# Attention schedule on TensorE: side work directly behind its slot's scores, values one slot later in runs of two or three, side work spread over the head

## The edit

The order of TensorE in a slot becomes scores, piece, values. The values no longer have fixed slots: `value_slots` walks the slots and places up to three chunks in a slot without a piece; in a slot with a piece none, or two once the values are four or more chunks behind; never a chunk later than n = g-2, and the first chunk of a block not before three slots after the last of the block before. `xy_out` on VectorE follows the slot of the block's last values. In the table the projections of the next pair start at `PACE[kt]` (0, 16, 32, 48, 64, then steps of 12.5 slots, to 201) in place of 14*kt (to 210), row sums start at 8n+12 in place of 8n+9, a piece goes to an odd slot only if its deadline is more than `SLACK` = 5 slots past, and of the two slots kept free of pieces in each 64 one is left. `row_sums` has one more wait, on `p_done`.

```diff
--- before.py
+++ after.py
@@ -25,6 +25,8 @@
 NQU = HP * NQT
 NR = 24
 NXB = 3
+PACE = [16 * kt if kt < 4 else 64 + 25 * (kt - 4) // 2 for kt in range(16)]
+SLACK = 5
 SWAP = [i + 1 if i % 2 == 0 else i - 1 for i in range(32)]
 
 
@@ -65,7 +67,7 @@
         out = []
         for i in range(WIN // 8):
             n = p * 32 + i
-            out.append((("sum", n), 1, 8 * n + 9, 8 * n + 12, []))
+            out.append((("sum", n), 1, 8 * n + 12, 8 * n + 14, []))
         for q in range(NQT):
             t = p * NQT + q
             e = 64 * (t + 1)
@@ -79,7 +81,7 @@
         if p + 1 < HP:
             for kt in range(KT):
                 n = (p + 1) * KT + kt
-                b = w + 14 * kt
+                b = w + PACE[kt]
                 out.append((("K", n), 2, b, b + 4, [(("V", n - 1), 1)]))
                 back = ("K", n)
                 if kt < NQT:
@@ -90,7 +92,7 @@
                 out.append((("V", n), 2, b, b + 13, [(back, 1)]))
             for g in range(4):
                 n = (p + 1) * KT + 4 * g + 3
-                b = w + 14 * (4 * g + 3)
+                b = w + PACE[4 * g + 3]
                 out.append((("nK", 4 * (p + 1) + g), 1, b, b + 14 if g < 3 else b + 8,
                             [(("K", n), 6)]))
             out.append((("qb", p + 1), 1, w + 8, w + 60, []))
@@ -113,7 +115,7 @@
         left = 0
         g = 0
         while todo or left:
-            if g % 64 in (4, 5) and g > 8 and g < NCH:
+            if g % 64 == 5 and g > 8 and g < NCH:
                 g += 1
                 continue
             if left:
@@ -129,16 +131,16 @@
                         continue
                     if all(k in self.done and self.done[k] + dl <= g for k, dl in t[4]):
                         best = t
-                if best is not None and (g % 2 == 0 or best[3] < g or g >= NCH):
+                if best is not None and (g % 2 == 0 or best[3] + SLACK < g or g >= NCH):
                     todo.remove(best)
                     self.number(best[0])
                     self.at[g] = (best[0], 0, best[1])
                     if best[1] > 1:
                         begun, left = best, best[1] - 1
                         g += 1
-                        if g % 2 == 1 and best[3] >= g:
+                        if g % 2 == 1 and best[3] + SLACK >= g:
                             g += 1
-                        while g % 64 in (4, 5) and 8 < g < NCH:
+                        while g % 64 == 5 and 8 < g < NCH:
                             g += 1
                         continue
                     self.done[best[0]] = g
@@ -146,21 +148,39 @@
         self.end = g
 
 
-def value_slots():
+def value_slots(plan):
+
+
 
     at = {}
-    for t in range(NQU):
-        for c in range(KC):
-            g = 64 * t + (4 if c < 2 else 5 if c < 4 else c + 2)
-            at.setdefault(g, []).append(64 * t + c)
-    return at
+    last = {}
+    n = 0
+    g = 0
+    while n < NCH:
+        room = 3
+        if g in plan.at and g < NCH:
+            room = 0 if g - 2 - n < 4 else 2
+        while room and n < NCH and n <= g - 2:
+            if n % KC == 0 and n > 0 and g < last[n // KC - 1] + 3:
+                break
+            at.setdefault(g, []).append(n)
+            if n % KC == KC - 1:
+                last[n // KC] = g
+            assert g < n + NR - 8
+            n += 1
+            room -= 1
+        g += 1
+    for (kind, i), done in plan.done.items():
+        if kind == "T1":
+            assert done > last[i] + 1
+    return at, last
 
 
 def build_program():
     nc = bass.Bass("TRN2", target_bir_lowering=False)
     plan = Plan()
     use, done = plan.use, plan.done
-    vat = value_slots()
+    vat, vlast = value_slots(plan)
     END = plan.end + 2
     NUSE = plan.count
 
@@ -480,6 +500,7 @@
 
             def row_sums(n):
                 g = ps_g[use["sum", n] % 2]
+                pe.wait_ge(p_done, 8 * n + 8)
                 for j in range(4):
                     for odd in range(2):
                         c = (8 * n + 2 * j + odd) % NR
@@ -622,10 +643,10 @@
             for g in range(END):
                 if g < NCH:
                     scores(g)
+                if g in plan.at:
+                    piece(*plan.at[g])
                 for n in vat.get(g, ()):
                     values(n)
-                if g in plan.at:
-                    piece(*plan.at[g])
 
         @blk.scalar
         def _(act):
@@ -963,10 +984,11 @@
                     negate(0)
             neg_at = {done["gT", p] + 5: p for p in range(1, HP)}
             rows_at = {done["bS", 4 * p + 3] + 5: p for p in range(HP)}
+            xy_at = {g: t for t, g in vlast.items()}
             row_at = done["bV", 4 * HP - 1] + 17
             for g in range(END):
-                if g % 64 == 1 and g > 1 and g // 64 <= NQU:
-                    xy_out(g // 64 - 1)
+                if g in xy_at:
+                    xy_out(xy_at[g])
                 if g in neg_at:
                     negate(neg_at[g])
                 if g in rows_at:
```

## What the kernel has to compute

```python
def reference(x):                      # x: (2, 8192, 1024), 16 heads of 64
    # attention: q, k, v = x @ Wq + bq, x @ Wk + bk, x @ Wv + bv
    # rotary embedding on q and k (interleaved pairs)
    scores = einsum('bhqd,bhkd->bhqk', q, k) / sqrt(64)
    ctx = einsum('bhqk,bhkd->bhqd', softmax(scores), v)
    x = layernorm(x + ctx)
    # feed-forward with the row before: xr, xk mix x and x_prev by mu_r, mu_k
    r = sigmoid(xr @ W_r.T)
    out = r * (square(relu(xk @ W_k.T)) @ W_v.T)
    return layernorm(x + out)
```

## Where the time went without the edit

| | |
|---|---|
| time, median of 3 runs | 2789.89 us (2789.5 to 2792.29) |
| time of the profiled execution | 2793.56 us |
| its span, slowest core / all cores | 2792.0 us / 2775.9 to 2792.0 us |
| mean granted TensorE clock, by core | 0.968 to 0.972 |
| busy TensorE matmul (PE) | 2344.2 us (84%) |
| busy ScalarE (ACT) | 2329.0 us (83%) |
| busy VectorE (DVE) | 1044.1 us (37%) |
| busy GpSimd (POOL) | 263.0 us (9%) |
| chain that ended last, by engine | PE 46%, ACT 25%, issue 13%, DVE 7% |

### One profiled run, no edit

One profiled execution on the slowest core, in us unless ns is written; L12 is line 12 of the kernel. 1 busy time (PEld: TensorE's weight loads), 2 busy tenths in 40 slices (PEclk: granted clock), 3 DMA queues, 4 the chain that ended last, 5 costly groups with the idle time before them and its releaser, 6 DMA issues.

```text
span 2792.0 us, 73853 instructions; the slowest of 8 cores (2775.9 to 2792.0 us)
## 1 busy us (share of the span) xinstructions
PE 2344.2 (84%) x28696; PEld 1093.9 (39%) x28696; DVE 1044.1 (37%) x2190; ACT 2329.0 (83%) x2314; POOL 263.0 (9%) x267
## 2 busy tenths in 40 slices
PE   4679998999899989998999899989998777726777
PEld 2434443444344434443444344434444333313333
DVE  4534333433343325332533253324333111136665
ACT  3569999999999999999899989999999999933444
POOL 1111100100010001000100010001000000004220
PEclk9989999999999999999999999999999999967889
DMA  9977661222122212221222222211220500040201
GB/s 273 307 148 163 148 170 48 82 81 99 55 96 81 94 42 100 83 98 54 81 100 81 73 74 87 100 62 62 100 81 24 95 6 5 5 154 31 91 31 61
DMA packets 66562, 252.98 MB, mean 91 GB/s; under 512 B 7092, under 2 KB 23732, under 8 KB 47414
## 3 DMA queue, kind: packets, MB, share of 16 engines
q1 hardware_dynamic: 62342, 218.89, 23.0%
q0 software_dynamic: 3888, 29.36, 6.4%
HBM read 244.03 MB, written 33.56 MB: 99 GB/s over the span
## 4 chain that ended last, share of the span: by engine, by line
PE 46%; ACT 25%; issue 13%; DVE 7%; DMA 3%; DVEq 3%; ACTq 1%; SPq 1%; POOL 0%; POOLq 0%
ACT pt L671 23%; PE ps_s L589 15%; PE ps_g L410 7%; PE ps_x L608 7%; PE ps_g L488 6%; PE ps_g L422 6%; DMA pt<-xT 2%; DVE xk_sb L1277 1%; PE ps_g L435 1%; PE ps_m L1101 1%; PE ps_g L530 1%; DVE xr_sb L1274 1%; PE ps_g L453 1%; DVE rk L749 1%; DVE y_sb L1297 1%
## 5 line engine op out<-in xcount | busy, mean ns | idle before, releaser
L671 ACT ACTIVATE pt<-ps_s,mhat 128x1024 bf16<-128x1024 f32 x2048 | 2131.8, 1116 | 167.6 <-PE ps_s L589 160.1
L589 PE MATMUL ps_s<-qT,kT 64*64 64x512 bf16 x8192 | 839.6, 396 | 226.6 <-ACT pt L671 204.6
L608 PE MATMUL ps_x<-pt,v_sb 64*64 64x512 bf16 x4096 | 793.8, 376 | 14.7 <-DVE ctxT L864 11.5
L608 PE MATMUL ps_y<-pt,v_sb 64*64 64x512 bf16 x4096 | 769.3, 377 | 0.0
L589 PEld LDWEIGHTS ps_s<-qT,kT 64*64 64x64 bf16 x8192 | 263.2, 103 | 867.7 <-issue 830.3
L843 DVE TENSOR_TENSOR ssum<-ps_g,ssum 128x512 f32<-128x512 f32 x224 | 154.9, 691 | 510.3 <-PE ps_g L488 503.9
L410 PE MATMUL ps_g<-xt,w_sb 128*128 128x512 bf16 x1024 | 271.7, 392 | 61.1 <-ACT xt L660 50.2
L701 POOL TENSOR_TENSOR ksq<-kT 128x512 bf16<-128x512 bf16 x128 | 132.8, 1038 | 1760.5 <-DVE kT L754 1728.2
L422 PE MATMUL ps_g<-w_sb,xt 128*128 128x128 bf16 x4096 | 272.1, 220 | 7.9 <-DVE kpre L769 6.6
L488 PE MATMUL ps_g<-pt,ones_sb 128*32 128x512 bf16 x4096 | 268.9, 383 | 3.0 <-DVE sbf L870 3.0
L608 PEld LDWEIGHTS ps_x<-pt,v_sb 64*64 64x64 bf16 x4096 | 253.4, 104 | 42.4 <-issue 23.2
(11 more groups left out here) (138 smaller groups left out, 1471.2 us busy)
## 6 DMA issues: line engine op xcount, KB each, us to landing
xt<-xT_spill SPq DMA_DIRECT2D x96, 1024.0 KB, 5.2
pt<-xT SPq DMA_DIRECT2D x16, 2048.0 KB, 15.7
cs_sb<-cs SPq DMA_DIRECT2D x128, 256.0 KB, 3.0
xt<-xT POOLq DMA_DIRECT2D x16, 1024.0 KB, 13.5
xT_spill<-xt SPq DMA_DIRECT2D x16, 1024.0 KB, 8.9
ctx_spill<-ctxn SPq DMA_DIRECT2D x32, 256.0 KB, 2.3
xo<-x_own SPq DMA_DIRECT2D x4, 2048.0 KB, 9.3
out<-y_sb SPq DMA_DIRECT2D x16, 512.0 KB, 2.9
```

Of the source, the lines that this page charges most:

```text
L589: r = pe.matmul(ps_s[n % 2][half * 64:half * 64 + 64, h * 512:(h + 1) * 512], kT[p % 2][h * 64:h * 64 + 64, c * 128 + half * 64:c * 128 + ...
L608: r = pe.matmul(acc[h * 64:h * 64 + 64, :], v_sb[p % 2][half * 64:half * 64 + 64, c * 128 + h * 64:c * 128 + h * 64 + 64], pt[half * 64:ha ...
L671: act.activation(pt[:, g % NR * 1024:(g % NR + 1) * 1024], ps_s[g % 2][:, :], AF.Exp, bias=mhat[:, g // WIN:g // WIN + 1], scale=0.125).th ...
```

## Forecast, written ahead of the run

The prediction took ScalarE's back-to-back exponentials in the attention as the bound, with only 160.1 us of waits for scores to win. About 112 us would go: 2790 - 112 = 2678 us, range 2645 to 2735 us.

## Timing with the edit

Faster: a run takes 4.0% less time than it did.

The changed kernel is faster: the ratio of its time to that of the kernel before is 0.9597 (95% interval 0.9578 to 0.9616), which on 2789.69 us is about 2677 us, 112 us less. That core had a granted clock of 0.969 and a span of 2654.2 us, beside 0.972 and 2779.4 us of core 0 of the kernel before: 125.2 us apart.

A forecast was written before the change was run, and what follows sets the result against it.

The forecast's parts named there:

- The cause that it named: TensorE in attention: values and side work both separate scores from the next, 1.55 us; moving values out gives about 1.34 us.
- the wait that it let nearly vanish: ScalarE's exponential after a slot with side work, 0.21 us late; the shorter gap would remove nearly all of that.
- the neighbouring side work that it called rare: Attention: side work in neighbouring slots costs 0.41 us each; the table's new pace and slack make such neighbours rare.
- its pace of an exponential: ScalarE in attention: four back-to-back exponentials take 4.13 us, about 1.03 us each.
- the loop: Attention, two slots: 0.2 us to scores, 1.34 gap, 0.53 to exponential; 2.07 us against 2.06 for two exponentials.
- the prediction's first step: Attention: values leave the gap behind scores of a slot with side work, 1.55 to 1.34 us; the wait nearly vanishes.
- 45 to 50 us of the 160.1 us: ScalarE's waits for scores that stay: value catch-up, late side work in odd slots, Q projections, head-pair starts.
- The floor of 2630 us: Whole kernel: only ScalarE's waits for scores can be won, so about 2790 - 160 = 2630 us.
- the 112 us forecast: ScalarE's waits for scores in attention: about 112 us of 160.1 go, nearly all on the path.

## Review

### Why the prediction was right

The forecast was 2678 us with a range of 2645 to 2735 us; the time is about 2677 us. The cause that it named is the main one. That the two numbers agree to 1 us is in part luck, since three of its steps missed: the wait that it let nearly vanish was about halved, the neighbouring side work that it called rare was not, and its pace of an exponential was too slow.

**The cause.** It is the place of the value matmuls: moved out of the gap behind the scores of a slot with side work, they give 87 of the 112 us by themselves. The prediction said that values and side work together stood between the scores of a slot with side work and the next scores, 1.55 us, and that the exponentials had to wait because the loop was then too long: from the end of the exponential that frees a PSUM tile to the scores, over the gap to the next scores, to the exponential that reads them. With the values moved to the slot without side work the gap measured 1.29 to 1.34 us (1.34 was forecast), and the waits of the exponentials fell on core 0 from 149.5 us in 473 waits to 47.0 us in 141. With the moved values alone, on the old table of side work, the kernel was 87 us faster (ratio 0.9688, 0.9592 to 0.9785); with the values moved the wrong way, into the slots that have side work, the gap grew to 1.80 us, the waits to 277.6 us and the time to 2908.8 us. TensorE was not simply too full: in the changed kernel it sat idle for 150.0 us before scores on core 0, 147.0 us of it until an exponential had freed the tile. The same runs of two or three values were in both, so it is their side of the next scores that counts.

The start times of the exponentials, laid beside the table of side work, tell where the time is lost. Each entry is the sum over slots of the time between the starts of two exponentials less 1.005 us, the pace of one that waits for nothing (worked out below), on core 0 of each profiled execution; in brackets the number of pieces of side work.

| kernel | behind a piece standing alone | behind a piece with one in the slot before or after | other slots | sum |
|---|---|---|---|---|
| before | 102.4 us (659) | 119.0 us (283) | 14.2 us | 235.6 us |
| before, with the new table alone | 135.5 us (760) | 79.6 us (182) | 5.5 us | 220.6 us |
| values moved, table of before | 59.3 us (659) | 76.6 us (283) | 14.1 us | 150.1 us |
| changed | 56.9 us (760) | 51.2 us (182) | 7.4 us | 115.5 us |

On the same table the moved values gave 43.1 us behind pieces standing alone and 42.4 us behind the others. So the prediction's first step, that the wait behind a lone piece nearly vanishes, missed: it went from 0.155 us a piece to 0.090 us on the old table and 0.075 us on the new one.

**The spread table is the smaller part.** The prediction also held that side work in neighbouring slots cost 0.41 us each and that the new table would make it rare. The table alone gave 18 us (ratio 0.9935). It makes such neighbours fewer, not rare: counted in the two tables, 195 of 942 pieces had one in the next slot, and 134 still have. A piece taken out of such a row is not free either: with the new table alone the loss behind pieces with a neighbour fell by 39.4 us, and that behind pieces standing alone grew by 33.1 us. The two parts give 87 and 18 us alone and 112 us together, so within their intervals they add. "Rare" was wrong; what took off much of that cost was again the move of the values, since three neighbouring pieces now put scores 1.31 us apart, with 0.20 us of idle time before an exponential in place of 0.41 us.

**The order in the slot is nothing.** Side work ahead of the values, in the kernel before and at its fixed slots, gave 0.9983 (0.9954 to 1.0012), and the values ahead of side work in the changed kernel gave 0.9559 (0.9495 to 0.9623), not slower than the change, though there only 19 of 942 pieces share a slot with values. Either way the sum of what stands between two scores is the same, 1.55 us in the former. The prediction had named the move out of the gap, not the order, as what helps. The Trainium skill, "TensorE: Matmul & The Clock Gate", section "The mechanism" of its part on packing, says that matmuls start and end strictly in program order. The trace agrees on the starts: with side work ahead of the values, scores began at 1008.48, side work at 1008.81, values at 1009.79 and the next scores at 1010.03 us, behind both.

**What stays had the right size, in part by luck.** The prediction left 45 to 50 us of the 160.1 us that the slowest core waited, an estimate without a sum behind it. Left were 45.9 to 51.4 us on cores 0 to 3, 47.0 us on core 0, where it had been 149.5 us. But it took 1.03 us for one exponential, dividing a group of four by four, and called the waits all that could be won. Two groups of the kernel before, core 0, in its timeline of ScalarE are

```profile
1004.64 8.15 ACT L671 ACTIVATE pt<-ps_s,mhat 128x1024 bf16<-128x1024 f32 x8 [0.19 <-PE ps_s L589]
...
1059.57 4.13 ACT L671 ACTIVATE pt<-ps_s,mhat 128x1024 bf16<-128x1024 f32 x4 [0.19 <-PE ps_s L589]
```

so four more exponentials cost 8.15 - 4.13 = 4.02 us, and one 1.005 us. 2047 of these are 2057 us, while from the first to the last exponential the changed kernel still takes 2172.8 us, 116 us more, of which only 47.0 us are listed as waits for scores. The rest is in gaps too short to be listed and in starts that no longer overlap: the timeline of the changed kernel, core 0, has

```profile
999.38 70.20 ACT L692 ACTIVATE pt<-ps_s,mhat 128x1024 bf16<-128x1024 f32 x68
```

as one group without idle time, and yet 70.20 / 68 = 1.03 us each. The prediction had set the loop, 0.2 us to the scores, 1.34 us of gap and 0.53 us to the exponential, at 2.07 us beside 2.06 us for two exponentials. That the two were nearly equal hid two errors. In the trace of the changed kernel, core 0, scores that wait for a tile start 0.145 us after the exponential's end, so that the loop is 0.145 + 1.34 + 0.52 = 2.01 us. And exponentials that follow each other overlap: each lasts 1.114 us at a pace of 1.005 us, so on a ScalarE that never waits the exponential at the end of the loop, the third after the one that frees the tile, would start 3 x 1.005 - 1.114 = 1.90 us after that one's end, not 2.06 us. The loop around a piece is therefore still 0.11 us too long, not 0.01 us, which goes with the 0.075 us lost on the average behind a lone piece. The floor of 2630 us was too high for the same reason: by the pace of 1.005 us the slowest core of the kernel before lost 243.0 us, not 160.1 us. And the saving was not all in waits: on core 0, 102.5 us were, not the 112 us forecast, and 16.3 us lay in the busy time of the exponentials.

**What the runs leave open.** Of the 115.5 us that the changed kernel still loses on core 0, the slots without side work, those with three chunks of values among them, hold 7.4 us, and the first eight slots of the seven later head pairs 3.7 us; the rest stands behind side work. No run removes the neighbouring side work altogether, nor was it tried what spreading the projections, the later row sums and the slack are worth one by one. Nor was it tried whether the values ahead of the side work are worth the few microseconds by which that run lay lower, within the intervals.

### What to carry to other kernels

With two PSUM tiles in turn between a producer and a consumer, look at the loop of two: the producer may start when the consumer frees a tile, and whatever the producer's engine does between two of its starts is on that loop. Hold it against the time that the consumer leaves when it never waits, overlap of its instructions counted (here 1.90 us, not twice 1.03 us). Sort filler work by which side of the next start it stands on, put the heavy piece in one gap and the light ones in the other, and do not expect anything from the order within one gap. Filler that is taken out of a crowded place still costs where it goes (here 39.4 us won and 33.1 us lost). Take the pace of a back-to-back group from the difference of two group lengths, as a group without listed idle time may still hold gaps.

### What the runs showed of the hardware

A group that the profile shows as busy throughout is not the engine at its peak: 68 exponentials took 70.20 us in a stretch with side work, 1.03 us each, and 1.005 us is the pace by the difference of groups of eight and four. Scores that waited for a PSUM tile began 0.145 us after the end of the exponential that freed it, and an exponential that waited for scores 0.52 us after their start (changed kernel, core 0).

The granted clock was 0.86 in the stretch 2200:2500 of the kernel with the values in the slots with side work (core 3), a mean over changes between its two levels, 2.4 and 1.2 GHz, where TensorE was busy for 226.54 of 300 us; it was 0.98 in the stretch 1600:1900, with 267.74 us busy. In the changed kernel (core 0) it was 1.00 in the stretch 2200:2321, with TensorE busy for 88.67 of 121 us. What the lower clock cost was not separated; the head pair that holds most of it took 34 us more than in the kernel before.
